# The shifted copy of the motif stage in three transfers, and a fourth slot for delta and du in the convolution layer

**Profiler page.** How to read it: one execution, slowest core, us unless ns; L and a number is a source line. 1 busy time by engine, 2 the same in 40 slices (tenths; PEclk the granted TensorE clock), 3 DMA queues, 4 the chain that set the end, 5 groups by cost and what they waited for, 6 DMA issues and landing times. The chain is left out here.

```text
span 3897.8 us, 26756 instructions
## 1 busy us (share of the span) xinstructions
PE 2856.5 (73%) x6104; PEld 653.9 (17%) x6104; DVE 3266.7 (84%) x2104; ACT 2051.6 (53%) x2278; POOL 2350.9 (60%) x1004
## 2 busy tenths in 40 slices
PE   5768878887887788116576666778778877887887
PEld 2111111111111112011111112111111111111111
DVE  1899999999999995374888741999999999999993
ACT  3466565656555663113555424456564656656562
POOL 0677767777776764002565522677767867776773
PEclk9677788878788788557798778677787788778877
DMA  2655546564655553003424403564637555554642
GB/s 46 144 126 138 136 121 151 124 143 107 151 132 131 131 125 87 16 4 77 104 74 104 111 11 69 132 141 117 161 95 161 128 131 125 137 136 121 151 124 62
DMA packets 140331, 436.95 MB, mean 112 GB/s; under 512 B 33383, under 2 KB 34093, under 8 KB 139869
## 3 DMA queue, kind: packets, MB, share of 16 engines
q1 hardware_dynamic: 140188, 435.53, 46.4%
HBM read 307.50 MB, written 6.82 MB: 81 GB/s over the span
## 5 line engine op out<-in xcount | busy, mean ns | idle before, releaser
L809 POOL TENSOR_TENSOR L_read<-L_state,L_c_rows 128x1024 f32<-128x1024 f32 x768 | 1810.2, 2364 | 753.0 <-DVE L_state L900 470.9
L900 DVE TENSOR_TENSOR_SCAN L_state<-L_decay,L_b_ps 128x1024 f32<-128x1024 f32 x768 | 1755.8, 2286 | 29.0 <-DVE L_b_ps L885 1.9
L619 PE MATMUL L_y_ps<-L_read,L_fold 128*64 128x512 f32 x3072 | 1257.8, 914 | 394.3 <-POOL L_read L809 374.4
L885 DVE TENSOR_TENSOR L_b_ps<-L_du,L_b_ps 128x1024 f32<-128x1024 f32 x768 | 937.6, 1221 | 232.3 <-issue 143.5
L745 ACT ACTIVATE L_decay<-L_delta,L_a_neg 128x1024 f32<-128x1024 f32 x768 | 876.4, 1145 | 406.3 <-DVE L_state L900 405.4
L735 ACT COPY L_b_ps<-L_b_rows 128x1024 f32<-128x1024 f32 x256 | 260.0, 1016 | 340.6 <-DVE L_state L900 220.7
L619 PEld LDWEIGHTS L_y_ps<-L_read,L_fold 128*64 128x64 f32 x3072 | 188.5, 162 | 1355.1 <-POOL L_read L809 1013.1
L1417 POOL TENSOR_TENSOR L_read<-L_state,L_c_rows 128x1024 f32<-128x1024 f32 x96 | 236.7, 2471 | 201.3 <-PE L_y_ps L1213 113.4
L1525 DVE TENSOR_TENSOR_SCAN L_state<-L_decay,L_b_ps 128x1024 f32<-128x1024 f32 x96 | 219.5, 2286 | 3.3
L594 PE MATMUL L_side_ps<-L_dbl,L_w_dt 128*128 128x512 f32 x216 | 181.7, 937 | 49.5 <-DVE L_sq_b L871 26.9
L594 PE MATMUL L_side_ps<-g_cm,L_w_u 96*128 (+1 forms) x216 | 179.8, 921 | 44.9 <-ACT L_u L663 37.4
(11 more groups left out here) (313 smaller groups left out, 2760.7 us busy)
## 6 DMA issues: line engine op xcount, KB each, us to landing
L_c_rows<-L_bc_dram SPq DMA_DIRECT2D x580, 256.0 KB, 4.0
L_b_rows<-L_bc_dram SPq DMA_DIRECT2D x580, 256.0 KB, 4.2
L_delta<-L_delta SPq DMA_DIRECT2D x204, 256.0 KB, 5.8
L_du<-L_du SPq DMA_DIRECT2D x140, 256.0 KB, 5.7
L_du<-L_u SPq DMA_DIRECT2D x64, 256.0 KB, 6.0
L_bc_dram<-L_dbl SPq DMA_DIRECT2D x40, 128.0 KB, 3.4
L_delta<-L_delta_a SPq DMA_DIRECT2D x16, 256.0 KB, 5.9
L_du<-L_du_a SPq DMA_DIRECT2D x16, 256.0 KB, 6.5
```

The costliest lines, as they stand in the source:

```text
L619: m = nc.tensor.matmul(y_ps[i * BLK:(i + 1) * BLK, c, :], fold[:, :], y_half(t, o, i), start=first, stop=last, skip_group_check=True)
L809: nc.gpsimd.tensor_tensor(read[:, t % READS, :], state[:, t % STATES, :], c_rows[:, g % 2, :], ALU.mult).then_inc(multiplied, 1)
L885: nc.vector.tensor_tensor(to[:, :], du2[:, d * NBLK + c, :], row[:, :], ALU.mult).then_inc(injected, 1)
L900: nc.vector.tensor_tensor_scan(state[:, t % STATES, way], decay[:, t % DECAYS, way], fed[:, way], 0.0, ALU.mult, ALU.add).then_inc(scanned, 1)
```

**Old kernel.**

| what | value |
|---|---|
| measured time, median of 3 runs | 3905.7 us (3900.73 to 3906.48) |
| the profiled execution's own time | 3899.57 us |
| its span | 3897.8 us |
| VectorE busy | 3266.7 us (84%) |
| TensorE matmuls busy | 2856.5 us (73%) |
| GpSimd busy | 2350.9 us (60%) |
| ScalarE busy | 2051.6 us (53%) |
| DMA, mean | 112 GB/s |

**Computes.**

```python
# L1: products of a map with shifted copies of itself, floored, summed over a 3 x 3 fold
motif_nn = jnp.take_along_axis(motif, u_max[..., None, None], axis=3)
term = jnp.floor(motif * motif_nn * c_max[..., None, None] / Cg)
out_ser = motif * batch_mask + term
for k in range(K * K):
    ki, kj = (k // K, k % K)
    out = out.at[:, :, :, ki:ki + Hm, kj:kj + Wm].add(ser2[:, :, :, k])

# L2: depthwise convolution, then a scan over the 1024 positions with 16 states of 192 channels
u = silu(conv(xin) + conv_b)
delta = jax.nn.softplus(dt + dt_proj_b)
dA = jnp.exp(delta * A)
dBu = delta * u * Bv
h = dA * h + dBu                      # over positions
y = sum_n(h * Cv) + u * Ds
```

**Change tried.** The shifted copy becomes three transfers, of 64, 48 and 15 partitions, and VectorE waits for all three. In the convolution layer delta2 and du2 get four slots in place of three; block q of an image uses slot (3 x image + q) mod 4. A copy now waits for the readers of what was in its slot, four blocks back (for block 0, block 2 of the image before the current one; for block 1, block 0 of the current image). SyncE issues block 0 of the next image after the loads for the last pair of states (g = NP - 2) and before the next image's loads of C and B; blocks 1 and 2 follow those, as before.

```diff
             sp.wait_ge(below_ready, 1)
             sp.wait_ge(f_ready, banks_in)
-            sp.dma_start(below[0:127, :, :], f[1:128, :, :]).then_inc(below_ready, 16)
+            for a, z in ((0, 64), (64, 112), (112, 127)):
+                sp.dma_start(below[a:z, :, :], f[a + 1:z + 1, :, :]).then_inc(below_ready, 16)
...
-            dve.wait_ge(below_ready, 17)
+            dve.wait_ge(below_ready, 1 + 3 * 16)
...
-    NT, NJ = CONV_TILES, 2
+    NT, NJ, SLOTS = CONV_TILES, 2, NBLK + 1
...
-        delta2 = sb("delta2", [128, NBLK, L])
-        du2 = sb("du2", [128, NBLK, L])
+        delta2 = sb("delta2", [128, SLOTS, L])
+        du2 = sb("du2", [128, SLOTS, L])
...
+        def slot(image, q):
+            return (image * NBLK + q) % SLOTS
...
-                        sp.dma_start(dst[quarter(side), q, :], src[0][quarter(q), :]).then_inc(done, 16)
+                        sp.dma_start(dst[quarter(side), slot(image, q), :], src[0][quarter(q), :]).then_inc(done, 16)
...
                 sp.wait_ge(sp_du, image * NJ + q // 2 + 1)
-                if image > 0:
-                    sp.wait_ge(decay_ready, (image - 1) * NT + NT - NBLK + q + 1)
-                copy_rows(delta2, delta, q, delta2_in[q])
-                if image > 0:
-                    sp.wait_ge(injected, (image - 1) * NT + NT - NBLK + q + 1 + INJECT0)
-                copy_rows(du2, du, q, du2_in[q])
+                was, last = divmod(image * NBLK + q - SLOTS, NBLK)
+                if was >= 0:
+                    sp.wait_ge(decay_ready, was * NT + NT - NBLK + last + 1)
+                copy_rows(delta2, delta, image, q, delta2_in[q])
+                if was >= 0:
+                    sp.wait_ge(injected, was * NT + NT - NBLK + last + 1 + INJECT0)
+                copy_rows(du2, du, image, q, du2_in[q])
...
                     if g == CONV_STORE and turn.next is not None:
                         store_bc(turn)
+                    if g == NP - 2 and turn.next is not None:
+                        copy_block(turn.next, 0)
                 if turn.next is not None:
-                    for q in range(NBLK):
+                    for q in range(1, NBLK):
                         copy_block(turn.next, q)
```

More of the change, by code:

```diff
@@ L1057, in _, with copy_rows @@
                 sp.dma_start(to, src).then_inc(weights, 16)
-            def copy_rows(dst, src, q, done):
+            def copy_rows(dst, src, image, q, done):
                 for side in range(2):
                     if q < 2:
-                        sp.dma_start(dst[quarter(side), q, :], src[0][quarter(q), :]).then_inc(done, 16)
+                        sp.dma_start(dst[quarter(side), slot(image, q), :], src[0][quarter(q), :]).then_inc(done, 16)
                     else:
                         for i, s in halves():
-                            sp.dma_start(dst[quarter(side), q, s], src[1][quarter(i), :]).then_inc(done, 16)
+                            sp.dma_start(dst[quarter(side), slot(image, q), s], src[1][quarter(i), :]).then_inc(done, 16)
             def copy_block(image, q):
                 sp.wait_ge(sp_du, image * NJ + q // 2 + 1)
-                if image > 0:
-                    sp.wait_ge(decay_ready, (image - 1) * NT + NT - NBLK + q + 1)
-                copy_rows(delta2, delta, q, delta2_in[q])
-                if image > 0:
-                    sp.wait_ge(injected, (image - 1) * NT + NT - NBLK + q + 1 + INJECT0)
-                copy_rows(du2, du, q, du2_in[q])
+                was, last = divmod(image * NBLK + q - SLOTS, NBLK)
[5 more added lines that the diff above has]
+                copy_rows(du2, du, image, q, du2_in[q])
             def store_bc(stage):
@@ L1365, in _ @@
                     act.wait_ge(scanned, number * NT + t - DECAYS + 1 + SCAN0)
-                    nc.scalar.activation(decay[:, t % DECAYS, :], delta2[:, c, :], ACT.Exp,
+                    nc.scalar.activation(decay[:, t % DECAYS, :], delta2[:, slot(number, c), :], ACT.Exp,
                                          scale=a_neg[:, c, p:p + 1]).then_inc(decay_ready, 1)
@@ L1502, in inject_tile @@
                     dve.wait_ge(scanned, T + SCAN0)
-                nc.vector.tensor_tensor(to[:, :], du2[:, c, :], row[:, :], ALU.mult).then_inc(injected, 1)
+                nc.vector.tensor_tensor(to[:, :], du2[:, slot(number, c), :], row[:, :], ALU.mult).then_inc(injected, 1)
                 return to
```

**After the run.** The edit saved 1.6% of the run time.

| what | before | after |
|---|---|---|
| measured time, median | 3906.09 us (3900.73 to 3906.71, 4 runs) | 3844.60 us (3840.08 to 3847.25, 4 runs) |
| span of the profiled execution | 3897.8 us | 3838.3 us |
| VectorE busy | 3266.7 us | 3266.5 us |

The ratio is 0.9844, with a 95% interval from 0.9827 to 0.9861: 61.5 us faster at the medians. VectorE does the same work, so the gain is waiting of VectorE that is gone.

A forecast was written before the change was run, and what follows sets the result against it. VectorE was taken to set the pace in both changed places, waiting for copies between partitions. The terms summed as 3905.7 - 42.7 - 14 = 3849 us, range 3841 to 3859.

The forecast's parts named there:

- VectorE's wait for the shifted copy goes as a whole, and nothing new appears behind it: Motif stage: VectorE's 42.70 us idle before its fourth product vanishes, with nothing new waited for; term -42.7 us.
- One engine carries the copy: Motif stage: one DMA engine of sixteen carries the 1524 KB, at a share of 0.06 and 27 GB/s.
- The three transfers take about 7 us: Motif stage: at 217 GB/s the split copy takes about 7 us, landing near 1600, before VectorE needs it at 1608.67.
- the 15 partitions alone on one engine: Motif stage: should only the 15 partitions (180 KB) stay on one engine, they take 6.7 us at 27 GB/s.
- Copying block 0 early gains 14 us, 8 to 20: Convolution layer, three image boundaries: some 22 us of waits shrink by the earlier copy; term -14 us, between -8 and -20.
- One to 3 us remain at each boundary: Convolution layer: loads and blocks 1 and 2 still crowd each image boundary, leaving 1 to 3 us of each wait.
- the crowd of loads: Image boundaries: loads of C and B and blocks 1 and 2 (3 MB at 217 GB/s, 14 us from 2039.6).
- The copy of block 0 can start when du is computed: Convolution layer, image boundary: block 0's copy can start at 2031.65, when du is computed, instead of 2043.34.
- this way to the other side: Block 0 delays C and B some 20 us a boundary, transfers share one engine: about 3966 us; chance of slower 0.01.
- The terms of the two stages: Motif stage -42.7 us for the shifted copy, and convolution layer -14 us for the waits at image boundaries.

**Why the prediction was right.**

The main cause of the 61.5 us is the motif stage: VectorE waited 42.70 us for a copy of 127 partitions that ran on one DMA engine of sixteen, and split into 64, 48 and 15 partitions it is waited for no longer. The rest of what the change did, 13.1 us, comes from the convolution layer, where SyncE copies the first block of delta and du for the next image earlier than before. An image boundary is the start of an image's tiles, where VectorE needs du, in three blocks of 64 channels, and ScalarE's copy of the B rows.

- **VectorE's wait for the shifted copy goes as a whole, and nothing new appears behind it: right.** The stretch up to the fourth product fell from 65.5 to 22.8 us, 42.8 us where 42.7 were forecast. With the three transfers alone, and the convolution layer as before, the kernel took 3850.5 us, against 3897.1 us for the kernel before on the same chip (ratio 0.9885, 0.9869 to 0.9902).
- **One engine carries the copy: right, and the reason is its number of partitions.** The DMA share was 0.06 at 27 GB/s while 127 partitions were copied. Cut into 113 and 14 the wait was 36.8 us at the same share and speed; cut into 112 and 15 there was none, and 1344 KB landed in 7.5 us. The Trainium skill, "DMA: Bandwidth & Descriptors", section "Why a DMA increments its semaphore by 16 and not by 1", states that a transfer is spread over the largest number of engines, up to 16, that divides the size of the slowest dimension of both its source and its destination. The runs agree: the primes 127 and 113 stayed on one engine, 112 did not, and the small packets of the transfers number 1 with 127 partitions, 1 + 14 with 113 and 14, and 16 + 15 with 112 and 15.
- **The three transfers take about 7 us: somewhat too short.** The engines were busy from the issue at 1591.84 to 1602, about 10 us, still 7 us before the data is needed. The prediction's other case, the 15 partitions alone on one engine, didn't come: the three transfers have 47 small packets, 16 + 16 + 15, and the DMA share falls from 0.67 in the half microsecond before 1601 straight to 0.02 in the next.
- **Copying block 0 early gains 14 us, 8 to 20: right in sum.** The layer's scans took 440.1 us in place of 453.2, 13.1 us less; with the four slots and the early copy alone, the shifted copy again in one transfer, the kernel was 13.5 us faster (3883.6 against 3897.1 us, ratio 0.9965, 0.9951 to 0.9979).
- **One to 3 us remain at each boundary: too small.** VectorE's waits in the first four tiles of images 2, 3 and 4 were 9.2, 7.1 and 7.0 us before (sums of the idle times ahead of its injections) and are 6.5, 2.5 and 3.5 us after. So 12.6 us remain, not 3 to 9; in the three other traces with this order of the queue it was 9.8 to 11.9 us. The miss lies mainly at the first of the three boundaries, with 5.3 to 6.5 us in the four traces, where the others kept 2.1 to 3.5 us. The start was also larger, 23.3 us and not 22, and 2.4 us of small waits elsewhere in the layer went too. That the sum came so near is in part luck: these errors cancel. The prediction named the crowd of loads, but not that the wait would pass from du to B, which is loaded behind C and shares the engines with blocks 1 and 2. With B loaded ahead of C the second and third boundary showed no wait in their first three tiles, and the layer took 434.0 us; the first still lost 5.8 us, now to the copies of blocks 1 and 2.
- **The copy of block 0 can start when du is computed: right, and its place in the queue gives the gain.** At the second boundary it was issued at 1987.14, as soon as GpSimd had made du. With four slots but block 0 issued where it was, the layer took 451.5 us and its first tiles waited for du as before (7.3, 4.4 and 4.4 us). Whether the fourth slot is needed is open: before, the old block 0 had been read 4.2 to 5.2 us ahead of the load of C, so that three slots with the earlier issue might do nearly as well.
- **Copies ahead of the loads of C and B could delay them by some 20 us: this way to the other side didn't come.** At the second boundary C was issued at 1995.12 and B at 1996.26, and the last of block 0's copies had been issued by 1990.3, 4.8 us before C; at the first and third boundary that was 2.7 and 4.8 us before C. C waits for GpSimd's use of the old C rows, which ends later than the computation of du, and B stands behind C.

The forecast was 3849 us and the kernel took 3844.6 us. The terms of the two stages give 42.8 + 13.1 = 55.9 us, where 56.7 were forecast; the interval of the ratio, 54 to 68 us, holds that. Of the 59.5 us between the profiled spans, 4.8 us lie in two stretches with unchanged code, which vary by 3 to 4 us from trace to trace and were shortest in the trace with the highest granted clock there, 0.86 and 0.85, against 0.81 in both before. Whether some us of the measured medians, too, are the change's by a way not seen here is left open: the scatter is as large.

**What to carry to other kernels.**

When an engine waits for a copy and the DMA share in that window is near 0.06, look at the number of partitions in the copy before its bytes: a shift by one partition gives 127, a prime. Cut it into pieces whose numbers of partitions have large divisors up to 16; 112 and 15 did it with one more issue. For the refill of a buffer at a boundary, find out first what stands ahead of it in its queue; here an extra slot without an earlier issue gained nothing (451.5 us, against 451.7 and 453.2 with three slots), and with it the next transfer in the queue became the wait. Read from the trace when the old place is free before paying for another slot. The length of a stretch, read in several traces, shows 6 us that medians of a 3.9 ms kernel don't.

**What the runs showed of the hardware that was not expected.**

Where the slow transfer of 113 partitions was in flight on one engine, SyncE's issue of the 14 partitions behind it took 18.0 us; the issue behind a transfer of 112 took no more than 0.9 us. In the changed kernel one of the three issues took 2.9 us. What holds the issue wasn't tried. At the start of the motif stage, with the same code ahead of it in all eight kernels, the traces lie between 1580.7 and 1589.8 us. That range of 9.1 us is about as large as the one of the eight times of the kernel before on one chip, 3892.0 to 3901.6 us. The stretch from the last scan to the end took 66.2 or 66.3 us at a granted clock of 0.81, 64.5 or 64.6 us at 0.84 and 63.0 us at 0.85.
